# Layer statistics on ScalarE instead of VectorE in a selective scan with a mixture of experts, with three loads and stores and one sum moved

## The chip, the core and the metric

The kernel runs on one core of a Trainium2 chip. The metric is the device time of one execution, in microseconds (us). The engines are TensorE (PE in the profile, PEld for its weight loads), VectorE (DVE), ScalarE (ACT), GpSimd (POOL) and SyncE (SP), which here only issues DMAs. Each engine works through its own list of instructions in order, and the engines wait for each other by semaphores.

## What is computed

For x of 4096 tokens by 512 channels, float32:

```python
x = x + attn(layernorm(x))      # selective scan, 16 states a channel
x = x + ffn(layernorm(x))       # 8 experts, the best 2 of each token

# layernorm:  (x - mean) / sqrt(var + 1e-5) over the 512 channels
# attn(u):    x_dbl = u @ x_proj.T;  delta = softplus(x_dbl[:128] @ dt_proj.T + bias)
#             h_t = exp(delta_t * A) * h_{t-1} + delta_t * u_t * B_t
#             y_t = sum over states of h_t * C_t, plus u_t * D
# ffn(z):     router logits of the rms-normed z, softmax, top 2;
#             down(gelu(gate(z)) * up(z)) of the two chosen experts, weighted
```

## The kernel before

**Chunks and steps.** The tokens are cut into 8 chunks of 512 (4 blocks `t` of 128). A chunk has 64 steps `s`: 16 states times 4 blocks `k` of 128 channels, one step for each scan instruction. Every engine's list is written out by hand over `st`, the step counted through all chunks (512 scan steps, then a tail): for each step, an engine emits what falls on it.

In a step ACT makes the decay exp(delta A) for two steps ahead (`decay`, into two PSUM banks), POOL the drive delta u B (`drive`, into a ring of 8 buffers `dbu`), DVE scans (`scan`), PE transposes the scanned states back to tokens (`transpose_h`, 5 steps behind, into two banks), and DVE adds them, times C, onto `x1` (`accumulate`, 6 steps behind). In chunks 0, 1 and the start of 2, half of the blocks are instead scaled by ACT (`scale`) and summed by PE (`add_up`).

**Prologue and epilogue.** During the steps of chunk c two more chunks are served. `prologue` prepares chunk c + 1: SP loads `x_in` (`load_x` at `SP_XIN`), DVE takes mean and variance (`stats`, `aggregate`, from `DV_ST` = 12 on), POOL turns them into a scale and a shift (`inverse_root` at `GP_R`), ACT normalizes (`norm_x`), PE transposes and projects, ACT makes softplus in two parts (`softplus_1`, `softplus_2`, from `AC_Z` on), and POOL finishes delta and delta u (`time_step`, `times_u`). POOL also writes the base x + u D into `x1` (`skip`, `residual`, from `GP_BASE` on); `skip` waits until the store of the chunk that had this half of `x1` has landed (`x1_stored`). `epilogue` finishes chunk c - 1: mean and variance of `x1` (from `dv_st` = 3 on), `norm_x1`, the router, the sorting of the rows into regions of the experts in HBM, and the store of `x1` (`store_x1` at `sp_x1`).

**Expert tiles.** The sorted rows are worked off in 71 tiles of 128 rows, from step 36 of chunk 2 on. For a tile PE transposes the rows (`transpose_rows`), multiplies by gate and up (8 pieces) and by down (4 pieces, `down`); ACT copies (`copy_xT`), makes gelu (which loads another activation table before and the old one after) and weighs (`weigh`); DVE multiplies gate and up (`gate`). `piece_step` lays the pieces on steps by a budget: `room(s)` is what PE has free in step s, in passes (a piece is 2 passes), and the 8 tiles of a chunk (25 passes each) are spread in proportion to it. What is left after the last scan step runs in the tail. SP loads w_gu (2 MB, two buffers), w_down (1 MB, one buffer up to tile 36, then two) and the rows, each at a step of `gate_up_at`, `down_at` and `rows_at`; `load_down` waits until the tile before has finished with the buffer. `spread_b`, also on SP, spreads a row of B over the partitions, 12 steps ahead.

The ring of four PSUM banks for everything else is dealt out at build time (`take_turn`); `full` and `taken_away` are the waits on it.

## Time and profile before

| | |
|---|---|
| Time, median of 3 runs | 1496.84 us (1488.23 to 1497.01) |
| The profiled run's own time | 1494.94 us |
| Its span, first to last instruction | 1493.2 us |
| Busy, share of the span | PE 88%, DVE 72%, POOL 68%, PEld 65%, ACT 58% |
| First scan to last scan | 34 to 1147 us |
| Tail (expert tiles alone) | 1147 to 1493 us |
| Granted TensorE clock, mean | 0.958 |
| Moved by DMA | 333 MB, mean 223 GB/s |

The shares are means over stages with different limits: DVE is busy nine tenths of the time up to 1147 us and hardly at all after it. The row of DMA in the profile's 40 slices goes from 0.2 to 0.3 early to 0.9 in the tail. The rows that the prediction uses are cut by stage.

### The profile page before, as it was taken

The numbers are of one execution on the slowest core, as the hardware profiler recorded it, in microseconds if no ns is written. First come the engines' busy times: TensorE is split into PE (matmuls) and PEld (weight loads), VectorE is DVE, ScalarE is ACT, GpSimd is POOL, SyncE is SP. The second block draws the span as 40 slices with busy tenths as digits, with TensorE's granted clock in tenths as the row PEclk, the third lists the DMA queues.
The fourth block names the chain that finished last, engine by engine and source line by source line (L and its number), as shares of the span: only waits on it lengthen the run. The fifth ranks groups of instructions, "written<-read, shape, count | busy, mean of one in ns | idle before, by whom it ended". The sixth has DMA issues, their size and how long they took to land. (4 is left out here: it accounts for less than half of the span.)

```text
span 1493.2 us, 24974 instructions
## 1 busy us (share of the span) xinstructions
PE 1316.1 (88%) x8222; PEld 977.7 (65%) x8222; DVE 1069.6 (72%) x1545; ACT 873.1 (58%) x1367; POOL 1015.3 (68%) x904
## 2 busy tenths in 40 slices
PE   4687786568989998999899989998979989999996
PEld 2344443336777677767776777676757778888874
DVE  2998997999989999999899989997999200000000
ACT  4677666645765676567656765675555433434432
POOL 4999979969966998699769976997683521111111
PEclk9798899888999999999999999999999999999998
DMA  3112220334697869786978697768786899999994
GB/s 108 49 32 72 71 86 30 99 145 154 211 295 228 256 222 302 246 257 220 322 226 257 217 305 243 254 219 273 251 285 204 285 354 348 338 330 338 327 337 127
DMA packets 152337, 333.00 MB, mean 223 GB/s; under 512 B 31312, under 2 KB 31824, under 8 KB 152208
## 3 DMA queue, kind: packets, MB, share of 16 engines
q1 hardware_dynamic: 136144, 293.31, 57.4%
q0 software_dynamic: 16064, 38.09, 11.1%
q8 instruction: 66, 1.08, 0.3%
q14 instruction: 63, 0.52, 0.1%
HBM read 284.36 MB, written 47.00 MB: 222 GB/s over the span
## 5 line engine op out<-in xcount | busy, mean ns | idle before, releaser
L569 POOL TENSOR_TENSOR dbu<-du,brep 128x512 f32<-128x512 f32 x512 | 674.5, 1434 | 97.6 <-DVE h L881 81.9
L881 DVE TENSOR_TENSOR_SCAN h<-bank,state,dbu 128x512 f32<-128x512 f32 x512 | 647.3, 1272 | 37.5 <-ACT bank L725 31.0
L1190 PEld LDWEIGHTS bank<-xT,w_gu 128*128 128x128 f32 x4544 | 532.6, 192 | 48.8 <-issue 48.8
L725 ACT ACTIVATE bank<-delta,a_neg 128x512 f32<-128x512 f32 x512 | 352.5, 690 | 340.1 <-DVE h L881 337.9
L1190 PE MATMUL bank<-xT,w_gu 128*128 128x128 f32 x4544 | 548.7, 276 | 0.4 <-issue 0.4
L1126 PEld LDWEIGHTS bank<-ident,h 128*128 128x128 f32 x2048 | 248.1, 147 | 256.6 <-DVE x L897 82.8
L1126 PE MATMUL bank<-ident,h 128*128 128x128 f32 x2048 | 330.4, 287 | 95.9 <-DVE x L897 70.4
L897 DVE SCALAR_TENSOR_TENSOR x<-bank,ct,x 128x512 f32<-128x512 f32 x440 | 320.1, 728 | 34.0 <-PE bank L1126 33.7
L598 POOL DMA_INDIRECT out<-ysb,aux x71 | 112.3, 1582 | 286.2 <-ACT ysb L786 223.9
L993 DVE TENSOR_TENSOR act<-act,bank 128x512 f32<-128x512 f32 x71 | 48.5, 683 | 287.1 <-PE bank L1190 287.1
L1202 PE MATMUL bank<-w_down,act 128*128 128x512 f32 x432 | 216.4, 617 | 26.3 <-issue 24.7
L1202 PEld LDWEIGHTS bank<-w_down,act 128*128 128x128 f32 x432 | 74.3, 196 | 78.6 <-issue 76.6
L786 ACT ACTIVATE ysb<-bank,aux 128x512 f32<-128x512 f32 x71 | 48.4, 682 | 116.2 <-PE bank L1202 116.2
L774 ACT ACT_TABLE_LOAD x71 | 91.1, 1283 | 1.3
L780 ACT ACT_TABLE_LOAD x71 | 91.1, 1283 | 1.2
L553 POOL DMA_INDIRECT sorted_rows<-rows,slot x64 | 64.3, 1005 | 37.9 <-DVE slot L950 27.6
L1136 PE MATMUL bank<-xt,ident 128*128 128x512 f32 x144 | 86.0, 683 | 0.0
L771 ACT COPY xT<-bank 128x512 f32<-128x512 f32 x71 | 41.3, 581 | 58.9 <-PE bank L1178 58.9
L778 ACT ACTIVATE act<-bank 128x512 f32<-128x512 f32 x71 | 42.4, 597 | 48.0 <-PE bank L1190 47.5
L1202 PE MATMUL bank<-delta,act 128*128 128x512 f32 x136 | 63.7, 606 | 3.6 <-issue 3.6
L1178 PE MATMUL bank<-ident,xt 128*128 128x128 f32 x284 | 43.8, 277 | 9.6 <-ACT act L778 6.6
L739 ACT ACTIVATE xt<-bank,ct 128x512 f32<-128x512 f32 x72 | 48.4, 673 | 5.1 <-PE bank L1126 5.1
(136 smaller groups left out, 924.8 us busy)
## 6 DMA issues: line engine op xcount, KB each, us to landing
w_gu<-expert_weights SPq DMA_DIRECT2D x71, 2048.0 KB, 9.6
w_down<-expert_weights SPq DMA_DIRECT2D x54, 1024.0 KB, 8.8
brep<-b_rows SPq DMA_DIRECT2D x127, 256.0 KB, 5.3
xt<-sorted_rows SPq DMA_DIRECT2D x71, 256.0 KB, 7.5
delta<-expert_weights SPq DMA_DIRECT2D x17, 1024.0 KB, 9.8
x_in<-x SPq DMA_DIRECT2D x8, 1024.0 KB, 7.9
out<-x SPq DMA_DIRECT2D x8, 1024.0 KB, 12.1
aux<-sorted_rows SPq DMA_DIRECT2D x142, 0.5 KB, 6.2
```

Of the source, the lines that this page charges most:

```text
L553: gp.indirect_dma_start(out=sorted_rows, out_offset=bass.IndirectOffsetOnAxis(ap=slot[:, k // TOP_K, k % TOP_K:k % TOP_K + 1], axis=0), in ...
L569: gp.tensor_tensor(dbu[:, st % BR], du[:, c % 2, k], brep[:, m % BRR], ALU.mult).then_inc(S["dbu_ready"], 1)
L598: gp.indirect_dma_start(out=out, out_offset=bass.IndirectOffsetOnAxis(ap=aux[:, g % AUXR, 0:1].bitcast(I32), axis=0), in_=ysb[:, g % 2], i ...
L725: nc.scalar.activation(da[st % DAR][:], delta[:, c % 2, k], ACT.Exp, scale=a_neg[:, k, n:n + 1])\
L774: nc.scalar.preload_act_table_set("gelu_apprx_tanh_and_others")
L780: nc.scalar.preload_act_table_set("natural_log_exp_and_others")
L881: V.tensor_tensor_scan(h[:, m % HG, k], da[st % DAR][:], dbu[:, st % BR], state[:, n, k:k + 1], ALU.mult, ALU.add).then_inc(S["scan_done"], 1)
L897: V.scalar_tensor_tensor(x1[:, c % 2, t], hT[q % HTR][:], ct[:, c % 2, t, n:n + 1], x1[:, c % 2, t], ALU.mult, ALU.add).then_inc(S["acc_do ...
L1126: last = nc.tensor.transpose(hT[q % HTR][:, k * P:(k + 1) * P], h[:, m % HG, k, t * P:(t + 1) * P], ident[:])
L1136: last = nc.tensor.matmul(ring_bank("y", c, t)[:], ident[:], xt[:, t], start=n == 0, stop=n == states(c) - 1)
L1190: last = nc.tensor.matmul(ring_bank(what, g)[:, j * P:(j + 1) * P], w_gu[:, g % 2, k, half * H + j * P:half * H + (j + 1) * P], xT[:, g % ...
L1202: last = nc.tensor.matmul(ring_bank("o", g)[:], act[:, g % 2, k, :], down_w[b][:, k, :], start=k == 0, stop=k == KB - 1)
```

## The change

Mean and variance go from DVE to ACT: for each block one ACTIVATE (Copy, scaled) adds up the mean in its accumulator and a second one (Square, with the mean as bias) the variance. Their full outputs are written to `xn` and `rows`, which are overwritten later. The scales differ by a power of the width, which `inverse_root` takes into account. ACT does the first at steps 12 to 16 (`AC_ST`) and the second at steps 3 to 7 (`ac_st`); DVE keeps the statistics of chunk 0's input.

Beside it: w_down is loaded in halves, the first as soon as the first two pieces of `down` before are done; `load_x` goes from step 2 to step 54 of the chunk before, and `store_x1` from step 7 to 33; the base of chunks 1 and 2 is made by PE (x through the identity, u through a diagonal of D, kept in a part of `w_gu` that is not in use yet) and copied by ACT, at steps 56 to 60; the four time-step products, their softplus and their delta start at steps 44, 45 and 54 instead of 47, 48 and 57 and come every third step instead of every second; `room` has no more terms for DVE's statistics.

```diff
-        EPI = dict(dv_st=3, sp_x1=7, gp_r=14, ac_n=12, gp_rms=15, ...
+        EPI = dict(ac_st=3, sp_x1=33, gp_r=14, ac_n=12, gp_rms=15, ...
-        SP_XIN, DV_ST, GP_R, AC_XN, PE_U, AC_U = 2, 12, 24, 22, 29, 30
+        SP_XIN, AC_ST, GP_R, AC_XN, PE_U, AC_U = 54, 12, 24, 22, 29, 30
-        PE_Z, AC_Z, GP_DELTA, GP_BASE = 47, 48, 57, 42
+        PE_Z, AC_Z, GP_DELTA, GP_BASE = 44, 45, 54, 42
+        PE_BASED, PE_BASE, AC_BASE = 2, 56, 57
...
-            passes += 1.9 * (s - at["dv_st"] in range(TB)) + 1.9 * (s - DV_ST in range(TB))
-            passes -= 2 * (s in range(PE_Z, PE_Z + 2 * KB, 2)) + 1 * (s == PE_CT) + 1 * (s == at["pe_lg"])
+            passes -= 2 * (s in range(PE_Z, PE_Z + 3 * KB, 3)) + 1 * (s == PE_CT) + 1 * (s == at["pe_lg"])
...
-        down_at = {FIRST_SLOT if g == 0 else piece_step[g, PIECES - 1] + 1 if g <= TWO else piece_step[g - 1, PIECES - 1] + 2: g
-                   for g in range(TILES)}
+        for g in range(TILES):
+            for half in range(2):
+                if g == 0:
+                    asked = FIRST_SLOT
+                elif g <= TWO:
+                    asked = piece_step[g, DOWN + KB // 2 * (half + 1) - 1] + 1
+                else:
+                    asked = piece_step[g - 1, PIECES - 1] + 2
+                down_at.setdefault(asked, []).append((g, half))
...
+        def base_made(eng, c, t):
+            if 1 <= c <= PE_BASED:
+                taken_away(eng, "base", c, t)
+            else:
+                eng.wait_ge(S["base_ready"], bases(c) + t + 1)
...
             def load_x(c):
-                wait(sp, "base_ready", c * TB)
+                if c >= 1:
+                    for t in range(TB):
+                        base_made(sp, c - 1, t)
...
+                    before = g - 1 if g <= TWO else g - 2
+                    if half:
+                        full(sp, "o", before)
+                    else:
+                        sp.wait_ge(S["down_half"], before + 1)
...
+            load_x(1)
...
-                    if s == SP_XIN:
-                        load_x(c)
+                    if s == SP_XIN and c < LAST:
+                        load_x(c + 1)
...
+            def mean(which, c, t, src, out, signal):
+                nc.scalar.activation(out, src, ACT.Copy, scale=float(DM) ** -1.5, accum_out=mv[:, which, t, 0:1]).then_inc(S[signal], 1)
+            def variance(which, c, t, src, out, signal, ready):
+                ac.wait_ge(S[signal], (c - (which == 0)) * TB + t + 1)
+                nc.scalar.activation(out, src, ACT.Square, bias=mv[:, which, t, 0:1], scale=-float(DM) ** -0.5,
+                                     accum_out=mv[:, which, t, 1:2]).then_inc(S[ready], 1)
+            def stats_x(c, i):
+                if i == 0:
+                    ac.wait_ge(S["x_in_done"], (c + 1) * 16)
+                    ac.wait_ge(S["stats_ready"], c)
+                    base_made(ac, c - 1, TB - 1)
+                if i < TB:
+                    mean(0, c, i, x_in[:, i], xn[:, i], "mean_ready")
+                if i > 0:
+                    variance(0, c, i - 1, x_in[:, i - 1], xn[:, i - 1], "mean_ready", "var_ready")
...
+            def copy_base(c, t):
+                full(ac, "base", c, t)
+                if t == 0 and c >= 2:
+                    ac.wait_ge(S["x1_stored"], c * 16)
+                nc.scalar.copy(x1[:, c % 2, t], ring_bank("base", c, t)[:]).then_inc(free("base", c, t), 1)
...
-                    if s in range(at["dv_st"] + 1, at["dv_st"] + 1 + TB):
-                        aggregate(1, s - at["dv_st"] - 1, "var2_ready")
-                    if s in range(at["dv_st"], at["dv_st"] + TB):
...
+            def base(c, t):
+                to = begin("base", c, t)
+                nc.tensor.matmul(to[:], ident[:], x_in[:, t], start=True, stop=False)
+                for k in range(KB):
+                    last = nc.tensor.matmul(to[:, k * P:(k + 1) * P], u[:, k, t * P:(t + 1) * P], d_diag[:, k], start=False,
+                                            stop=k == KB - 1)
+                ended(last, "base", c, t)
...
-                    pe.wait_ge(w_down_in[b], (n + 1) * 16)
                     taken_away(pe, "up", g)
+                if k % (KB // 2) == 0:
+                    pe.wait_ge(w_down_in[b][k // (KB // 2)], (n + 1) * 16)
...
+                if k == KB // 2 - 1:
+                    last.then_inc(S["down_half"], 1)
```

## Rows read from the trace of the kernel before

**Rows 1.** Windows, chunks 0, 1, 4, 7: us, then busy (x instructions), PEclk, DMA share, GB/s

```profile
33.90:140.40 106.50, 79.96 (x338) 44.19 (x338) 100.50 (x105) 80.18 (x144) 100.42 (x85) 0.87 0.19 52
140.40:264.20 123.80, 93.21 (x395) 50.15 (x394) 109.80 (x147) 82.39 (x148) 112.43 (x103) 0.89 0.22 71
...
553.10:701.70 148.60, 140.97 (x945) 109.07 (x945) 138.08 (x201) 99.01 (x159) 125.75 (x110) 0.99 0.79 256
...
999.80:1146.80 147.00, 130.45 (x892) 102.65 (x890) 134.35 (x193) 84.07 (x130) 101.89 (x87) 0.98 0.79 253
```

**Rows 2.** Timeline of DVE, steps 3 and 4 of chunk 4: start us, duration us

```profile
561.19 0.68 DVE L862 BATCH_NORM_STATS2 st<-x 128x6 f32<-128x512 f32 x1
561.79 1.26 DVE L881 TENSOR_TENSOR_SCAN h<-bank,state,dbu 128x512 f32<-128x512 f32 x1
562.97 0.72 DVE L897 SCALAR_TENSOR_TENSOR x<-bank,ct,x 128x512 f32<-128x512 f32 x1
563.62 0.17 DVE L866 BATCH_NORM_AGGREGATE mv<-st 128x2 f32<-128x6 f32 x1
563.71 0.66 DVE L862 BATCH_NORM_STATS2 st<-x 128x6 f32<-128x512 f32 x1
```

**Rows 3.** Waits of DVE in chunk 4: total us, times, longest us

```profile
DVE h L881 <- ACT bank L725: 3.7, 4, 2.5
DVE x L897 <- PE bank L1126: 3.7, 5, 1.7
```

**Rows 4.** Waits of DVE, chunks 0 (one row), 1 (two), 2 and 7 (one each)

```profile
DVE h L881 <- ACT bank L725: 4.7, 7, 1.4
...
DVE h L881 <- ACT bank L725: 7.7, 6, 4.2
DVE h L881 <- POOL dbu L569: 5.1, 7, 1.1
...
DVE x L897 <- PE bank L1126: 4.2, 3, 2.2
...
DVE x L897 <- PE bank L1126: 8.9, 3, 7.5
```

**Rows 5.** Timeline of ACT in chunk 4, two places: a gelu, and a softplus

```profile
581.92 1.28 ACT L774 ACT_TABLE_LOAD   x1
...
585.13 0.69 ACT L725 ACTIVATE bank<-delta,a_neg 128x512 f32<-128x512 f32 x1
585.76 1.51 ACT L749 ACTIVATE rows<-x,nmr,rstd 128x512 f32<-128x512 f32 x2
...
671.39 0.69 ACT L710 ACTIVATE delta<-bank,bdt 128x512 f32<-128x512 f32 x1
671.96 0.63 ACT L713 ACTIVATE zabs<-zabs 128x512 f32<-128x512 f32 x1
672.48 0.70 ACT L725 ACTIVATE bank<-delta,a_neg 128x512 f32<-128x512 f32 x1
```

**Rows 6.** Lines, whole span: busy us, mean ns | idle before

```profile
L743 ACT COPY state<-h 128x4 f32<-128x4 f32 x128 | 23.5, 184 | 0.0
```

**Rows 7.** Windows, steps 4 to 7 of chunk 4, columns as in rows 1

```profile
561.80:571.80 10.00, 7.49 (x63) 6.95 (x62) 10.00 (x18) 6.73 (x10) 8.90 (x7) 1.00 1.07 357
```

**Rows 8.** Waits of PE in `down`, chunk 4, then chunk 7

```profile
PE bank L1202 <- issue: 4.0, 2, 2.5
...
PE bank L1202 <- issue: 5.8, 1, 5.8
```

**Rows 9.** Loads of w_down in chunk 4 (line 477), from issue to landing

```profile
DMA to landing us min/median/max: 5.4/8.3/11.0
```

**Rows 10.** Timeline of PE in the tail: the row transposes of two tiles running

```profile
1230.91 0.60 PE L1178 MATMUL bank<-ident,xt 128*128 128x128 f32 x4
...
1241.93 0.60 PE L1178 MATMUL bank<-ident,xt 128*128 128x128 f32 x4
```

**Rows 11.** Timeline of PE at the start of chunk 1: a 512-wide product

```profile
141.36 1.02 PE L1136 MATMUL bank<-xt,ident 128*128 128x512 f32 x2
```

More of the change, by code:

```diff
@@ L169, in selective_scan_moe_kernel @@
         brep_in = [sem(f"brep_in{i}") for i in range(BRR)]
-        w_down_in = [sem(f"w_down_in{i}") for i in range(2)]
+        w_down_in = [[sem(f"w_down_in{i}_{half}") for half in range(2)] for i in range(2)]
         w_gu_in = [sem(f"w_gu_in{i}") for i in range(2)]
@@ L359, in selective_scan_moe_kernel @@
                         take_turn(st, st - s + AC_U + 2 * k, "u", c, k)
+                if s - PE_BASE in range(TB) and c <= PE_BASED:
+                    take_turn(st, st + AC_BASE - PE_BASE, "base", c, s - PE_BASE)
                 for what, first, last in (("rk", PE_RK, AC_RK), ("cb", PE_CB, AC_CB), ("ct", PE_CT, AC_CT)):
@@ L394, in taken_away, with bases @@
             eng.wait_ge(ring_free[b], n + 1)
+        def bases(c):
+            return TB * (c - PE_BASED if c > PE_BASED else 0)
+        def base_made(eng, c, t):
[3 more added lines that the diff above has]
+                eng.wait_ge(S["base_ready"], bases(c) + t + 1)
         class Chain:
@@ L462, in load_gate_up @@
                 wait(sp, "tables", batch_of(g))
+                if g == 1:
+                    full(sp, "base", PE_BASED, TB - 1)
                 if g >= 2:
@@ L467, in load_gate_up, with load_down @@
                   .then_inc(w_gu_in[g % 2], 16)
-            def load_down(g):
+            def load_down(g, half):
                 b, n = down_buffer(g)
@@ L517, in _ @@
                     load_gate_up(gate_up_at[st])
-                if st in down_at:
-                    load_down(down_at[st])
+                for g, half in down_at.get(st, ()):
+                    load_down(g, half)
             sp.wait_ge(S["x1_stored"], 16 * (NC + 1))
@@ L672, in norm_x, with stats_x1 @@
                     ac.wait_ge(S["stats_ready"], c + 1)
-                    wait(ac, "base_ready", c * TB)
+                    if c >= 1:
+                        base_made(ac, c - 1, TB - 1)
                 nc.scalar.activation(xn[:, t], x_in[:, t], ACT.Identity, bias=nmr[:, 0, t:t + 1],
                                      scale=rstd[:, 0, t:t + 1]).then_inc(S["xn_ready"], 1)
+            def mean(which, c, t, src, out, signal):
[8 more added lines that the diff above has]
+                    ac.wait_ge(S["stats_ready"], c)
+                    base_made(ac, c - 1, TB - 1)
+                if i < TB:
+                    mean(0, c, i, x_in[:, i], xn[:, i], "mean_ready")
+                if i > 0:
+                    variance(0, c, i - 1, x_in[:, i - 1], xn[:, i - 1], "mean_ready", "var_ready")
+            def stats_x1(c, i):
+                if i == 0:
+                    wait(ac, "rms_ready", c)
+                    ac.wait_ge(S["rows_out"], rows_sent(c - 1))
+                if i < TB:
+                    ac.wait_ge(S["acc_done"], adds((c + 1) * UNITS - TB + i + 1))
+                    if c < EARLY and i < HALF:
+                        taken_away(ac, "y", c, i)
+                    mean(1, c, i, x1[:, c % 2, i], rows[:, i, 0:DM], "mean2_ready")
+                if i > 0:
+                    variance(1, c, i - 1, x1[:, c % 2, i - 1], rows[:, i - 1, 0:DM], "mean2_ready", "var2_ready")
             def copy_u(c, k):
@@ L829, in _ @@
                 if c is not None:
+                    if s - at["ac_st"] in range(TB + 1):
+                        stats_x1(c, s - at["ac_st"])
                     for t in parts(s, at["ac_n"], max(2, at["per"])):
@@ L839, in _ @@
                 if c is not None:
+                    if s - AC_ST in range(TB + 1):
+                        stats_x(c, s - AC_ST)
                     for t in range(TB):
@@ L842, in _ @@
                             norm_x(c, t)
+                    if s - AC_BASE in range(TB) and c <= PE_BASED:
+                        copy_base(c, s - AC_BASE)
                     if s in range(AC_U, AC_U + 2 * KB, 2):
@@ L859, in _, with first_stats, first_aggregate @@
             own = Chain(dv, "vec_own")
-            def stats(which, src, t):
-                own.did(V.bn_stats(st6[:, which, t], src))
-            def aggregate(which, t, signal):
+            def first_stats(t):
+                own.did(V.bn_stats(st6[:, t], x_in[:, t]))
+            def first_aggregate(t):
                 own.so_far()
-                last = V.bn_aggr(mv[:, which, t], st6[:, which, t])
-                if t == TB - 1:
-                    last.then_inc(S[signal], 1)
-                else:
-                    own.did(last)
+                V.bn_aggr(mv[:, 0, t], st6[:, t]).then_inc(S["var_ready"], 1)
             def scan(st):
@@ L1209, in _ @@
             for k in range(KB):
-                last = nc.tensor.matmul(to[:, k * P:(k + 1) * P], ones[:], h[:, 0, 0, k * P:(k + 1) * P], start=True, stop=True)
+                last = nc.tensor.matmul(to[:, k * P:(k + 1) * P], ones[:], d_diag[:, k], start=True, stop=True)
             ended(last, "d")
@@ L1251, in _ @@
                         transpose_c(c)
-                    if s in range(PE_Z, PE_Z + 2 * KB, 2):
-                        time_rank(c, (s - PE_Z) // 2)
+                    if s - PE_BASE in range(TB) and c <= PE_BASED:
+                        base(c, s - PE_BASE)
+                    if s in range(PE_Z, PE_Z + 3 * KB, 3):
+                        time_rank(c, (s - PE_Z) // 3)
                 for g, r in pieces_at.get(st, ()):
```

77 lines of the change are left out of this document (33 added, 44 removed).

## The prediction

> **What bounds the kernel now.** I read the stage windows first, cut at every 64th scan (one chunk). Chunks 3 to 6 take about 149 us each; in chunk 4 VectorE (DVE) is busy 138.08 of 148.60 us, TensorE (PE) 140.97, ScalarE (ACT) 99.01, GpSimd (POOL) 125.75 [rows 1]. PE's busy time is modelled, so I price it otherwise: a tile of the expert stage starts every 11.02 us in the tail [rows 10], where nothing else runs on PE, and is 25 passes in the planner's unit: 0.441 us a pass. A chunk gives PE 64 passes of `transpose_h`, 43.5 of projections and routing, and 8 x 25 of tiles: 307.5 x 0.441 = 135.6 us. So PE has some 13 us of slack a chunk.
>
> The timeline of DVE shows why DVE sets the pace: scan, accumulate, scan, each starting before the last one's end. A scan holds DVE for 1.18 us, an accumulate 0.65; a step is 1.83 us, and a `bn_stats` beside it costs 0.60, a `bn_aggr` 0.09 [rows 2]. What is left is waits: in chunk 4 3.7 us for the decays of ACT and 3.7 us for transposes of PE [rows 3]; elsewhere as in [rows 4].
>
> The transposes are late because PE stands in `down`: it waits 4.0 us there in chunk 4 and 5.8 us in chunk 7 [rows 8]. That is w_down, which lands up to 11.0 us after its issue where 5.4 us is possible [rows 9]; it happens in steps 4 to 8, where the DMA engines are full (share 1.07) [rows 7]: `load_x` (1 MB) was issued at step 2, `store_x1` (1 MB) at step 7.
>
> **The change part by part.** Negative is time saved.
>
> *Statistics off DVE.* Per tile 0.60 + 0.09 = 0.69 us [rows 2]; 8 tiles a chunk: -5.5 us, 4 tiles in chunks 0 and 7: -2.8.
>
> *Statistics onto ACT.* Neither instruction is in the trace. A mean is an ACTIVATE with an immediate scale; the nearest (`L713`) holds ACT for 672.48 - 671.96 = 0.52 us. A variance has one pointer operand; the nearest (`L710`) holds it 0.57 us [rows 5]. Reading the accumulator out is not shown. Below it could be nothing, since no row excludes that; above, a whole small ACT instruction that overlaps nothing, 0.184 us [rows 6]. I take half, 0.1, since ACT instructions overlap their neighbours: a pair is 0.62 + 0.67 = 1.29 us a tile.
>
> By the Trainium skill's page "VectorE: DVE Perf Modes" (section "Two Vector instructions with no wait between them") an op that writes out its accumulator is two instructions, which is said of VectorE. If ScalarE did the same and nothing overlapped, the 0.184 would hold, and the sum below would be about 9 us worse; no row here shows it.
>
> Is this hidden? ACT must give the decay of scan s+2 after scan s. A scan and a decay take 1.26 + 0.69 us and two steps 3.66, so ACT may be 1.7 us late (1.1 in chunks 0 to 2, where half the accumulates are elsewhere and a step is 1.5 us). Working the new costs through the planner's loop puts gelu at steps 3, 10, 19, 28, 31, 39, 52 and 60 of chunks 3 to 6. A gelu with its two table loads is 585.13 - 581.92 = 3.21 us, a `norm_x1` 0.7 [rows 5].
> Steps 3 and 4: ACT 2 x 0.63 + 3.21 + 1.9 = 6.4, DVE 3.7; 2.7 - 1.7 = 1.0 us of stall.
> Steps 12 to 19: 8 decays 5.0, four pairs 5.2, four `norm_x1` 2.8, five copies 2.5, one `weigh` 0.6, one gelu 3.2: 19.3 us. DVE 8 x 1.83 + a gate of 0.6 = 15.2. 4.1 - 1.7 = 2.4 us of stall.
> So ACT gives back 3.4 of the 5.5 us. In chunk 0 it is, at steps 12 to 16, 5 x (0.63 + 0.29 for half a `scale`) + 5.2 = 9.8 us of ACT against 7.5 of DVE, less 1.1: 1.2. In chunks 1 and 2 four `norm_x1` and two copies (3.8) fall on the same steps, so 5.0 there and 1.2 for x1: 6.2. In chunk 7 1.0.
>
> *x, x1 and w_down.* 2 MB leave steps 2 to 12 of every chunk, and the first half of w_down is asked for one piece earlier. The new plan has `down` at steps 0, 5 to 7 and 13 to 15 where it was at 0 to 2, 6 to 7 and 13 to 14, so the load between two tiles gets 8 to 12 us. Of DVE's 3.7 us of waits on PE I take -3.0 in chunks 3 to 6, -6.2 of 8.9 in chunk 7, -1.0 of 4.2 in chunk 2 [rows 3, 4]. Bounds: nothing, and all of it. The added DMA issue costs SP 0.5 us a tile, and SP waits for others anyway.
> `store_x1` at step 33 is new ahead of POOL's `skip`, which waits for `x1_stored` at step 42, and POOL runs up to 8 dbu buffers ahead. Queued behind that wait are the `drive`s that feed DVE's scans. A store issued some 3 steps early lands about when POOL comes there; I take 0, at worst 1.5 us in each of 6 chunks.
> `load_x` at step 54 makes SP wait in chunks 0 and 1 for ACT's copy of the base at step 60; behind it stands `spread_b`, issued 12 steps ahead: 0.
>
> *Softplus spread to every third step.* ACT had a pair of `softplus` in two steps. I take -3.5 of the 4.7 us in chunk 0, -6.0 of 7.7 in chunk 1 [rows 4] (its longest, 4.2 us, is ACT waiting for POOL's delta), -1.1 of 3.7 in chunks 3 to 6 [rows 3], where a gelu still falls at step 52.
>
> *Base of two chunks by PE.* POOL is busy 112.43 of 123.80 us in chunk 1 and DVE waits 5.1 us for it [rows 1, 4]: -5.1. In chunk 0 (POOL 100.42 of 106.50) it only makes room, or POOL would be the next bound. On PE a tile is a 512-wide product (1.02 us for its two instructions [rows 11], some 0.9 once it overlaps its neighbours) and four 128-wide ones (two passes, 0.9): 1.8 us on four steps that already hold 0.9, against 1.5 us of DVE. 4 x (2.7 - 1.5) = 4.8 us, less the step or so by which PE may lag: +2.5 in each of chunks 0 and 1 (bounds 0 and 4.8).
>
> *Planner.* The stretch from step 36 on now holds 0.360 of a chunk's room instead of 0.329; chunk 2 so gets 0.25 tile more and the tail less: 0.25 x 11.02 = -2.7 us. PE's 135.6 us are now near the new chunk of 142: I add +1.0 a chunk in 3 to 6.
>
> **Sum.** Chunk 0: -2.8 + 1.2 - 3.5 + 2.5 = -2.6. Chunk 1: -5.5 + 6.2 - 5.1 - 6.0 + 2.5 = -7.9. Chunk 2: -5.5 + 6.2 - 1.0 = -0.3. Chunks 3 to 6: 4 x (-5.5 + 3.4 - 3.0 - 1.1 + 1.0) = -20.8. Chunk 7: -2.8 + 1.0 - 6.2 = -8.0. Tail -2.7. Together -42.3 us. The profiled run took 1494.94 us (span 1493.2, 1.7 around it); 1494.94 - 42.3 = 1452.6, and 1.9 us more if set against the median of 1496.84. I say 1452.
>
> **The rivals.**
> *ACT hides it.* The accumulator is free and the peaks are absorbed by waits that DVE has anyway: 3.4 x 4 + 1.2 + 6.2 x 2 + 1.0 = 28 us are not given back: 1424. For it: ACT is idle 49 us in chunk 4 [rows 1]. Against: the peaks are where gelu is.
> *POOL or PE becomes the bound.* The wait for `x1_stored` costs its 9 us, PE's base 4.8 instead of 2.5 twice, PE leaves 2 us more a chunk: +9 + 4.6 + 8: 1474. For it: in chunk 4 PE's slack shrinks from 13 to 7 us.
> *The moves do nothing.* w_down's halves land when the whole did, the store and x only crowd other steps: +12 + 6.2 + 1 = 19 us lost; with the same ACT peaks at the higher price of the readout (0.184 instead of 0.1, 112 times: +9) and the base's 4.6, 1485: within the noise of no change.
> *Slower: the accumulator readout.* ACT is in order, and each of the 112 statistics in the scan phase sits ahead of a decay. If an accumulating ACTIVATE costs x more than I took and ACT is the limit there, the loss is 112 x: the gain is gone at x = 0.38 us, and it is 1% slower at 0.52. At 0.6 us: 1452 + 67 = 1519. Against it: a small ACT instruction takes 0.184 us in all [rows 6].
>
> **How the numbers follow.** Forecast 0.50, ACT hides it 0.15, POOL or PE 0.16, the moves do nothing 0.11, slower 0.08. Faster by over 1% (below 1482; 1% is about what a measurement can tell from no change): the first three but for a few hundredths, and nothing of the rest: 0.78. Within 1%: 0.13. Slower: 0.09. The range goes from just below the second case, 1420, to the fourth, 1485; the forecast's own is 1438 to 1466.
>
> **What would show it.** Per chunk windows: chunks 3 to 6 at about 143 us, chunk 1 at 116, chunk 7 at 139, chunk 0 at 104. DVE's waits on ACT should rise in steps 4 to 9 and 16 to 20 by 3 us a chunk, DVE's waits on PE fall below 1, and PE's wait in `down` vanish. ACT's accumulating rows should take about 0.63 and 0.70 us, with at most a small row behind them. If ACT's windows in steps 12 to 19 are full and longer than 18 us, the fifth case holds; if POOL waits at `skip` over 2 us, the third. The prediction is wrong if DVE was not what chunks 3 to 6 waited for.

## The result, and the profile after

The kernel after takes 1457.03 us (median of four runs, 1456.64 to 1457.78); the kernel before, run beside it, 1493.28 us. The ratio is 0.9763 with a 95% interval of 0.9739 to 0.9788: faster by 2.4%, and 5.0 us above the forecast of 1452. The profiled run took 1456.64 us (span 1454.9), 38.3 us less than the 1494.94 of before.

The stage windows of after, cut like [rows 1] at every 64th scan; these are chunks 0, 1, 2, 4, 7 and the tail. The columns are the stretch, its length, the busy time of PE, PEld, DVE, ACT and POOL with their instructions, the granted clock, the DMA share and GB/s:

```profile
33.30:139.70 106.40, 81.66 (x377) 46.77 (x378) 98.14 (x97) 86.49 (x164) 94.25 (x79) 0.92 0.13 42
139.70:257.20 117.50, 97.59 (x436) 55.49 (x434) 104.43 (x131) 93.30 (x184) 101.64 (x94) 0.90 0.22 73
257.20:396.10 138.90, 105.69 (x582) 73.24 (x581) 127.07 (x173) 94.18 (x176) 115.02 (x104) 0.88 0.47 157
538.50:682.10 143.60, 139.82 (x943) 110.24 (x942) 134.19 (x186) 108.60 (x190) 127.36 (x111) 0.99 0.83 264
968.60:1106.20 137.60, 129.59 (x906) 103.87 (x907) 132.31 (x186) 88.97 (x145) 102.62 (x88) 1.00 0.84 274
1106.20:1454.90 348.70, 326.44 (x2191) 264.94 (x2189) 31.76 (x83) 136.68 (x169) 65.44 (x55) 0.98 0.92 305
```

Against [rows 1] chunk 4 went from 148.6 to 143.6 us; DVE is busy 3.9 us less in it (138.08 to 134.19), ACT 9.6 more (99.01 to 108.60). The groups of ACT by line show the new instructions (out<-in, shapes, count | busy us, mean ns | idle before them):

```profile
L720 ACT ACTIVATE rows<-x,mv 128x512 f32<-128x512 f32 x32 | 22.8, 714 | 0.0
L716 ACT ACTIVATE rows<-x 128x512 f32<-128x512 f32 x32 | 19.9, 623 | 2.3 <-DVE x L982 2.2
L720 ACT ACTIVATION_READ_ACCUMULATOR rows<-x,mv 128x1 f32 x32 | 6.1, 189 | 0.0
L716 ACT ACTIVATION_READ_ACCUMULATOR rows<-x 128x1 f32 x32 | 6.0, 188 | 0.0
```

The readout of the accumulator is an instruction of its own, 0.19 us long. How long it holds ACT is seen in ACT's timeline, steps 12 to 16 of chunk 4 (start, duration):

```profile
570.44 0.61 ACT L716 ACTIVATE xn<-x_in 128x512 f32<-128x512 f32 x1
570.96 0.19 ACT L716 ACTIVATION_READ_ACCUMULATOR xn<-x_in 128x1 f32 x1
571.05 0.71 ACT L720 ACTIVATE xn<-x_in,mv 128x512 f32<-128x512 f32 x1
571.66 0.19 ACT L720 ACTIVATION_READ_ACCUMULATOR xn<-x_in,mv 128x1 f32 x1
571.75 0.67 ACT L801 ACTIVATE bank<-delta,a_neg 128x512 f32<-128x512 f32 x1
```

From start to start: 0.52, 0.09, 0.61, 0.09, so a pair of statistics is 1.31 us of ACT. Last, the waits of chunk 4 on DVE and PE (total, times, longest), where [rows 3] and [rows 8] stood before:

```profile
DVE h L959 <- ACT bank L801: 4.0, 7, 1.2
DVE x L975 <- PE bank L1197: 2.0, 6, 0.9
PE bank L1274 <- DMA w_down<-expert_weights: 2.6, 3, 1.2
```

All lengths used below are of this kind, first scan to first scan, in us; "3 to 6" is the mean of those four chunks, the tail is from the last scan's end:

| kernel | chunk 0 | 1 | 2 | 3 to 6 | 7 | tail | median | ratio to before (95%) |
|---|---|---|---|---|---|---|---|---|
| before | 106.6 | 123.8 | 139.0 | 149.1 | 146.9 | 346.5 | 1493.28 | |
| after | 106.4 | 117.5 | 139.0 | 143.1 | 137.5 | 348.7 | 1457.03 | 0.974 to 0.979 |
| after, statistics on VectorE | 107.6 | 116.4 | 138.9 | 143.7 | 138.2 | 347.7 | 1459.05 | 0.977 to 0.980 |
| after, loads back | 106.5 | 117.4 | 138.7 | 143.0 | 137.1 | 348.8 | 1456.31 | 0.975 to 0.978 |
| after, softplus every 2nd step | 107.3 | 117.1 | 139.4 | 145.9 | 136.4 | 353.3 | 1472.64 | 0.986 to 0.989 |
| after, base on GpSimd | 106.9 | 125.6 | 137.7 | 143.7 | 137.2 | 348.9 | 1465.49 | 0.981 to 0.986 |
| after, old room | 106.4 | 117.6 | 137.0 | 151.7 | 137.9 | 354.3 | 1496.12 | 1.002 to 1.006 |
| after, narrow statistics | 105.5 | 113.8 | 136.6 | 140.8 | 136.6 | 346.7 | 1435.54 | 0.961 to 0.965 |
| after, half `down` | 106.4 | 117.5 | 138.9 | 141.6 | 136.1 | 322.7 | 1422.77 | one run |
| before, new room | 106.6 | 123.8 | 140.2 | 149.7 | 143.0 | 349.5 | 1497.03 | 1.001 to 1.005 |
| before, statistics on ScalarE | 106.9 | 125.6 | 137.4 | 147.4 | 141.8 | 352.4 | 1489.05 | 0.997 to 1.000 |
| before, statistics and room | 105.3 | 124.8 | 140.1 | 146.2 | 142.2 | 350.6 | 1483.30 | 0.992 to 0.996 |
| after, x statistics at 23, norm at 30 | 107.5 | 114.9 | 142.8 | 150.8 | 136.9 | 351.4 | 1490.91 | 0.998 to 1.001 |
| after, x statistics at 23, norm at 28 | 109.5 | 117.3 | 146.3 | 146.0 | 136.8 | 346.7 | 1475.00 | 0.986 to 0.991 |

Each ratio is to runs of the kernel before beside that kernel; their medians go from 1489.3 to 1493.3 us, so two rows that differ by less than some 4 us are not told apart by their times.

### The profile page after: what moved, and what is told of

It reads as the page before. It is cut to its first block, busy times and chain, and to the rows that moved or that the text cites. A ratio compares the mean times of both kernels' runs of the same rounds, so it can differ in the third digit from the quotient of the medians.

```text
span 1454.9 us, 25693 instructions
## 1 busy us (share of the span) xinstructions
PE 1312.9 (90%) x8302; PEld 988.8 (68%) x8302; DVE 1037.4 (71%) x1425; ACT 948.4 (65%) x1615; POOL 994.1 (68%) x888
## 4 chain that ended last, share of the span: by engine, by line
PE 52%; DVE 12%; POOL 10%; issue 9%; ACT 9%; DMA 5%; SPq 2%; DVEq 0%; POOLq 0%; ACTq 0%
PE bank L1261 25%; PE bank L1274 11%; POOL dbu L605 8%; PE bank L1197 7%; DVE h L959 4%; DVE x L975 3%; DMA w_down<-expert_weights 3%; PE bank L1226 2%; PE bank L1164 2%; PE bank L1157 2%; ACT bank L801 2%; PE bank L1186 1%; PE bank L1249 1%; DMA brep<-b_rows 1%; ACT rows L825 1%
## 5 line engine op out<-in xcount | busy, mean ns | idle before, releaser
L1261 PE MATMUL bank<-xT,w_gu 128*128 128x128 f32 x4544 | 557.1, 277 | 13.9 <-ACT u L832 9.0
L1197 PE MATMUL bank<-ident,h 128*128 128x128 f32 x2048 | 325.0, 285 | 72.5 <-DVE x L975 47.8
L1274 PE MATMUL bank<-w_down,act 128*128 128x512 f32 x432 | 208.0, 597 | 7.8 <-DMA w_down<-expert_weights 7.0
L1207 PE MATMUL bank<-xt,ident 128*128 128x512 f32 x144 | 81.5, 650 | 0.0
```

The lines of the kernel that those rows point to most:

```text
L1197: last = nc.tensor.transpose(hT[q % HTR][:, k * P:(k + 1) * P], h[:, m % HG, k, t * P:(t + 1) * P], ident[:])
L1207: last = nc.tensor.matmul(ring_bank("y", c, t)[:], ident[:], xt[:, t], start=n == 0, stop=n == states(c) - 1)
L1261: last = nc.tensor.matmul(ring_bank(what, g)[:, j * P:(j + 1) * P], w_gu[:, g % 2, k, half * H + j * P:half * H + (j + 1) * P], xT[:, g % ...
L1274: last = nc.tensor.matmul(ring_bank("o", g)[:], act[:, g % 2, k, :], down_w[b][:, k, :], start=k == 0, stop=k == KB - 1)
```

## The experiments

**The statistics back on VectorE.** From after, the two helpers of ACT are not called and DVE has its four `bn_stats` and `bn_aggr` at steps 3 and 12 again:

```diff
-                        stats_x1(c, s - at["ac_st"])
-                        stats_x(c, s - AC_ST)
+                    if s in range(at["ac_st"], at["ac_st"] + TB):
+                        own.did(V.bn_stats(st6[:, t], x1[:, c % 2, t]))
+                    if s in range(AC_ST, AC_ST + TB):
+                        own.did(V.bn_stats(st6[:, s - AC_ST], x_in[:, s - AC_ST]))
```

> The kernel after with only the statistics back on VectorE (bn_stats, bn_aggr); loads, softplus spacing, base and planner stay as after. By the prediction's sum the move is worth 5.5 us of VectorE a chunk less 3.4 us that ScalarE gives back, so chunks 3 to 6 should be 2.1 us longer each, chunk 0 1.6 longer, chunks 1 and 2 0.7 shorter, chunk 7 1.8 longer: +10.4 us in the chunks. In the tail, where ScalarE's statistics of the last chunk delay the x2 transposes by 3.3 us, it should gain 5 to 8. Together +2 to +6: 1459 to 1463. Rival 'ScalarE hides it': all 38.6 us of VectorE come back in the chunks, +30 in all: 1487. Rival 'the moves alone make the gain': no longer, 1450 or below.

Measured 1459.05: +2.0. Chunks 3 to 6 +0.6 each, chunk 0 +1.2, chunk 1 -1.1, chunk 7 +0.7, tail -1.0. Its interval, 0.977 to 0.980, overlaps that of after, 0.974 to 0.979. So the title's edit by itself is worth next to nothing at the end of the change, and "ScalarE hides it" falls: had it, 30 us would have come back. By stretch its two halves differ. In chunks 3 to 6, steps 0 to 7, where the statistics of x1 are made, are 1.2 to 1.9 us shorter with ScalarE's than with VectorE's (17.0 against 18.8 in chunk 4); steps 12 to 27, after those of x begin, are 0.7 to 1.4 us longer (37.6 against 36.2). No run moves one half alone.

**The loads back.** `load_x` at step 2, `store_x1` at step 7, and both halves of w_down asked for together:

```diff
-        SP_XIN, AC_ST, ... = 54, 12, ...          sp_x1=33
+        SP_XIN, AC_ST, ... = 2, 12, ...           sp_x1=7
-                    asked = piece_step[g, DOWN + KB // 2 * (half + 1) - 1] + 1
+                    asked = piece_step[g, PIECES - 1] + 1
-                        sp.wait_ge(S["down_half"], before + 1)
+                        full(sp, "o", before)
```

> The kernel after with x loaded at step 2, x1 stored at step 7 and the two halves of w_down asked for together, after the last product of the tile before, as before the change. The prediction's sum: VectorE's waits on TensorE come back, 3.0 us in each of chunks 3 to 6, 6.2 in chunk 7, 1.0 in chunk 2: +19 us, 1476, with TensorE's wait for w_down in `down` at 4 us a chunk again and the issue of w_down to its landing up to 11 us. Rival 'the moves do nothing': 1457 +- 3. Rival: they cost, since the store before POOL's `skip` costs 7.4 us in chunk 2 and 2.0 in chunk 3: 1448.

Measured 1456.31, no difference from after (1457.03). The waits of chunk 4 with the loads back:

```profile
DVE x L974 <- PE bank L1196: 2.4, 7, 0.8
PE bank L1273 <- DMA w_down<-expert_weights: 6.2, 4, 2.4
```

TensorE's wait for w_down is back, from 2.6 to 6.2 us, as expected; DVE's wait for TensorE goes only from 2.0 to 2.4. In this schedule the wait costs nothing; the paragraph on statistics and room shows one in which the loads do pay.

**Softplus on every second step.** `PE_Z, AC_Z, GP_DELTA` = 47, 48, 57 and a spacing of 2 in the lists, in the planner too.

```diff
-        PE_Z, AC_Z, GP_DELTA, GP_BASE = 44, 45, 54, 42
+        PE_Z, AC_Z, GP_DELTA, GP_BASE = 47, 48, 57, 42
```

> The kernel after with softplus on every second step from step 48 again (z at 47, POOL's delta at 57). By the prediction's sum VectorE waits for ScalarE 3.5 us more in chunk 0, 6.0 in chunk 1 and 1.1 in each of chunks 3 to 6: +13.9, 1471. Rival: the spread has only moved the wait (VectorE's new 2.69 us at step 48 of chunks 0 and 1, where z at step 44 stands ahead of the transposes): chunk 0 no longer than after, chunk 1 up by 2 to 3, 1457 to 1462.

Measured 1472.64: +15.6 where the sum said +13.9, but elsewhere: chunk 0 +0.9 and chunk 1 -0.4 (9.5 expected together), chunks 3 to 6 +2.7 each (1.1 expected), tail +4.6. In chunk 4 the excess is at steps 12 to 15 (10.2 us instead of 9.5), 20 to 23 (8.7 instead of 8.1) and 52 to 55 (10.5 instead of 9.5). Only the last holds softplus; working the planner's loop through, the old spacing also moves a gelu from step 10 to 11.

In chunks 0 and 1 the spread moved the wait instead of removing it. The waits of DVE and ACT in after at 106 to 115 us (within steps 45 to 49 of chunk 0):

```profile
DVE h L959 <- ACT bank L801: 2.9, 2, 2.7
ACT xt L815 <- PE bank L1197: 2.0, 1, 2.0
```

ACT's `scale` stands waiting for `transpose_h`, and the decays stand behind `scale`. Steps 44 to 47 of chunk 0 take 8.8 us in after and in the run with the base on GpSimd, 6.2 in before and in this run; at steps 48 to 63 the spread saves 3.5 us of this run's 31.2.

**The statistics alone.** The other side: the kernel before with the statistics on ACT and nothing else (w_down in two halves asked for together). Against after:

```diff
-        SP_XIN, AC_ST, ... = 54, 12, ...          sp_x1=33
+        SP_XIN, AC_ST, ... = 2, 12, ...           sp_x1=7
-        PE_Z, AC_Z, GP_DELTA, GP_BASE = 44, 45, 54, 42
+        PE_Z, AC_Z, GP_DELTA, GP_BASE = 47, 48, 57, 42
-        PE_BASED, PE_BASE, AC_BASE = 2, 56, 57
+        PE_BASED, PE_BASE, AC_BASE = 0, 56, 57
+            passes += 1.9 * (s - 3 in range(TB)) + 1.9 * (s - 12 in range(TB))
```

> The kernel before with the statistics on ScalarE and nothing else of the change (loads, softplus spacing, base on GpSimd, the planner's room as before). By the prediction's sum: chunks 3 to 6 -2.1 each, chunk 0 -1.6, chunks 1 and 2 +0.7 each, chunk 7 -1.8; the tail +3 to +8 by ScalarE's late statistics of the last chunk: 1486 to 1492, within 0.5% of before. Rival 'ScalarE hides it': -38.6 + 5: 1460, so that the other parts would be worth nothing. Rival 'softplus two steps apart and the new statistics collide': slower than before, 1500.

Measured 1489.05, 3.4 us below the 1492.41 beside it (ratio 0.9973 to 0.9995): as expected in sum. Chunks 3 to 6 are shorter by 1.7 each, chunk 7 by 5.1 (1.8 expected), the tail is longer by 5.9.

**The base on GpSimd.** POOL makes the base of chunks 1 and 2 too.

```diff
-        PE_BASED, PE_BASE, AC_BASE = 2, 56, 57
+        PE_BASED, PE_BASE, AC_BASE = 0, 56, 57
```

> The kernel after with the base of all chunks on GpSimd, as before. By the prediction's sum VectorE waits 5.1 us for POOL in chunk 1 again and 2.5 us less for TensorE in each of chunks 0 and 1: +0.1, 1457. Rival 'GpSimd is full there': without the room in chunk 0 its queue is late in chunk 1 and the chunk loses more, 6 to 9 us: 1464. Rival 'TensorE's base costs more than it saves': 1453.

Measured 1465.49: +8.5, as the rival "GpSimd is full there" had it. Chunk 1 is 125.6 us, 8.1 longer, with DVE's waits for POOL at 5.1 us as in [rows 4] and for ACT at 12.0 instead of 10.5. TensorE's base costs less than taken: steps 60 to 63 of chunk 0 are 6.8 us without it and 7.9 with it.

**Narrow statistics.** Each mean and variance over 64 columns:

```diff
+        NARROW = 64
...
-                    mean(0, c, i, x_in[:, i], xn[:, i], "mean_ready")
+                    mean(0, c, i, x_in[:, i, 0:NARROW], xn[:, i, 0:NARROW], "mean_ready")
...
```

> The kernel after with every mean and variance of ScalarE taken over 64 of the 512 columns: the same instructions and readouts in the same places, each about 0.4 us shorter, some 3.2 us of ScalarE less in each of chunks 1 to 6, where 10.8 are new. If ScalarE gives back what the prediction took (3.4 us a chunk in 3 to 6, 6.2 in chunks 1 and 2, 1.2 in chunk 0), most of it goes: chunks 3 to 6 -2.5 each, chunks 1 and 2 -4 each, 1457 - 19 - 2 in the tail: 1436. If it gives back what the waits after show (about 2 us in steps 12 to 22): chunks 3 to 6 -1 to -1.5, 1450. Rival 'another engine sets the pace now, ScalarE's statistics are hidden': 1455 to 1457.

Measured 1435.54: -21.5, where the prediction's give-back said 1436. Chunks 1 and 2 -3.7 and -2.4, chunk 0 -0.9, chunks 3 to 5 -3.1 on average, chunk 6 nothing (2.4 gained at steps 12 to 19 there too, 2.5 lost at steps 0 to 3). In chunk 4 steps 12 to 15 take 8.4 us instead of 9.5 and steps 16 to 19 7.3 instead of 9.1: 2.9 us. Steps 4 to 7 stay at 9.3, so the statistics of x1 are not what they wait for. The windows of steps 12 to 19, in after and then with narrow statistics, columns as above:

```profile
562.90:581.50 18.60, 16.40 (x111) 14.10 (x111) 15.76 (x18) 18.36 (x39) 15.41 (x17) 0.91 0.87 261
552.10:567.80 15.70, 15.37 (x115) 12.86 (x113) 15.34 (x18) 15.33 (x39) 13.71 (x14) 1.00 0.77 243
```

ACT is busy 18.36 of 18.60 us in after, and DVE's busy time hardly differs. So ScalarE does give back part of what it took over, at steps 12 to 19: 2.9 us in chunk 4, 2.4 in chunks 3, 5 and 6.

**Half of `down`.** Each `down` product over 256 of 512 columns, so that half of y is not computed.

```diff
-                last = nc.tensor.matmul(ring_bank("o", g)[:], ..., down_w[b][:, k, :], ...)
+                last = nc.tensor.matmul(ring_bank("o", g)[:, 0:DM // 2], ..., down_w[b][:, k, 0:DM // 2], ...)
```

> The kernel after with the `down` products over 256 of 512 columns, so half of y is not computed: TensorE needs about 4 passes a tile less, 8 x 4 x 0.44 = 14 us of the chunk's 135.6. The tail's tiles go from 11.02 to about 9.3 us each. In chunks 3 to 6: if TensorE sets the pace now (need 135.6 of 143 us plus its own waits) they shrink by 5 us or more each, to 138; if VectorE sets it (busy 134 and its waits), only its waits on TensorE can go, 3.9 us in chunk 4: -1 to -3 each; if ScalarE: none.

Measured in one run 1422.77. The tail falls by 26.0 us, its tiles 10.0 us apart and not 9.3; chunks 3 to 6 fall by 1.5 on average (+0.3, -2.2, -2.1, -2.1), although TensorE is busy about 10 us less in chunk 4 (129.50). TensorE does not set the pace of the chunks.

**The old room.** One line, in the planner only; no instruction is added or taken away, the pieces of the tiles stand at other steps.

```diff
             passes = 4.3 - 1
+            passes += 1.9 * (s - 3 in range(TB)) + 1.9 * (s - 12 in range(TB))
```

> The kernel after with the planner's room for VectorE's statistics in steps 3 to 6 and 12 to 15 back (1.9 passes each), so the tiles' pieces are placed nearly as before while VectorE has none of the work. The prediction's planner term: -2.7 in the tail by 0.25 tile, and what the new placing does for w_down: +3 to +6, 1461. Rival 'the placing is what chunks 3 to 6 gained, since pieces at steps 3 to 15 meet ScalarE's statistics': chunks 3 to 6 +3 each, 1470. Rival 'no part of it': 1457.

Measured 1496.12: +39 us, the whole gain and more, and far beyond each expectation. Chunks 3 to 6 are 8.6 us longer on average: 3.3 to 3.8 at steps 12 to 19, 3.9 to 4.9 at steps 40 to 63. Worked through the planner's loop, gelu stands at steps 4, 11, 17, 26, 31, 40, 53 and 61 of a chunk instead of 3, 10, 19, 28, 31, 39, 52 and 60. The waits of chunk 4, first steps 8 to 20 (563.8 to 594.2 us), then steps 40 to 52:

```profile
DVE h L960 <- ACT bank L802: 5.8, 4, 2.5
...
POOL x L624 <- DMA out<-x: 7.7, 1, 7.7
DVE h L960 <- POOL dbu L606: 3.9, 4, 2.4
```

In after the first of these is 1.9 us and there is no wait of DVE for POOL. So two things: the gelu of step 17 stands among x's statistics and the `norm_x1` (steps 12 to 19 take 21.9 us instead of 18.6), and POOL's `skip` waits 7.7 us for the store of x1, with the `drive`s behind it (steps 44 to 47 take 11.6 us instead of 9.2). The store lands later because of its place in SP's list, as the timelines of SP in chunk 4 show, here and then in after:

```profile
630.44 0.56 SPq L496 DMA_DIRECT2D w_gu<-expert_weights  x1
631.05 0.62 SPq L477 DMA_DIRECT2D out<-x  x1
```

```profile
613.99 0.63 SPq L476 DMA_DIRECT2D out<-x  x1
622.07 0.56 SPq L495 DMA_DIRECT2D w_gu<-expert_weights  x1
```

The old places put a load of w_gu at step 32, ahead of the store at step 33, and SP stands 6.2 us in the wait for its buffer; the new places put that load behind the store. So the store is issued 84.4 us into the chunk instead of 75.3 and lands at 100.1 instead of 89.0; in chunks 3 to 6 `skip` waits 7.1 to 8.1 us for it, in after 2.0 at most. The kernel before has the load at step 32 too, but its store at step 7. No run moved the store alone within these places, so how much of the 39 us this is stays a reading of the rows.

**The new room alone**, on the kernel before.

```diff
-            passes += 1.9 * (s - at["dv_st"] in range(TB)) + 1.9 * (s - DV_ST in range(TB))
```

> The kernel before with one edit: the planner no longer counts VectorE's statistics as room for TensorE in steps 3 to 6 and 12 to 15; VectorE still makes them. By the prediction's sum this is the planner term alone: -2.7 in the tail, and the new places of `down` (5 to 7, 13 to 15) give the w_down load more time: 1484 to 1490. Theory 'the places are the gain, whoever makes the statistics' (the kernel after lost 39 us with the old places): chunks 3 to 6 -4 to -8 each, 1460 to 1475. Theory 'the places matter only together with ScalarE's statistics (a gelu at step 17 on top of the statistics of steps 12 to 16) and the late store before POOL's `skip`': 1487 to 1493, as before.

Measured 1497.03, ratio 1.0010 to 1.0046: slightly slower. Chunk 7 gains 3.9 us, chunks 3 to 6 lose 0.6 each: DVE's wait for ACT falls from 3.7 to 2.0 us in chunk 4 and its wait for TensorE rises from 3.7 to 7.6, TensorE standing 5.1 us ahead of `down` in steps 8 to 20. The places are no gain by themselves. (With the old softplus spacing, which `room` counts too, they are not quite those of after: a gelu stands at step 11 instead of 10.)

**Statistics and room**, the kernel before with both: the diff of the statistics alone without its last line.

```diff
-            passes += 1.9 * (s - 3 in range(TB)) + 1.9 * (s - 12 in range(TB))
```

> The kernel before with the statistics on ScalarE and the planner's room that goes with it; loads, softplus spacing and base as before. Added up from the runs so far (after 1457; softplus back +15.6, base back +8.5, loads back 0): 1481. Theory 'the places collide with ScalarE's statistics wherever they are old': the step from the run with the statistics alone (1489) is -8 or more, with chunks 3 to 6 some 2 us shorter each, gone from ScalarE's waits in steps 8 to 24. Theory 'the old places only hurt through the late store and the new softplus spacing': 1489, no step.

Measured 1483.30, near the 1481 added up; the step from the statistics alone, 5.8 us, lies between the two theories. Chunks 3 to 6 are 1.2 us shorter than with the statistics alone: in chunk 4 steps 16 to 19 go from 9.9 to 7.4 us, but steps 12 to 15 from 12.2 to 12.7, where TensorE waits 4.6 us for w_down and DVE 3.9 for TensorE. Here the loads have something to remove, and a run above shows it: the one with softplus on every second step differs from this one in the loads and the base alone, and the base is an edit of chunks 1 and 2. The waits of chunk 7, in this run, then in that one, which has no wait for w_down there:

```profile
DVE x L974 <- PE bank L1196: 6.1, 5, 4.4
PE bank L1273 <- DMA w_down<-expert_weights: 3.7, 1, 3.7
```

```profile
DVE x L975 <- PE bank L1197: 0.2, 1, 0.2
```

Chunk 7 falls from 142.2 to 136.4 us. With the loads back but the new spacing it takes 137.1: either edit takes the wait away, so undoing one of them shows nothing there.

**The statistics of x later.** From after, `AC_ST` 12 to 23, with `norm_x` at step 30 and the transposes from 32; in the tail the last chunk's statistics on DVE.

```diff
-        SP_XIN, AC_ST, GP_R, AC_XN, PE_U, AC_U = 54, 12, 24, 22, 29, 30
+        SP_XIN, AC_ST, GP_R, AC_XN, PE_U, AC_U = 54, 23, 32, 30, 32, 33
```

> The kernel after with two edits that act in different stretches. In the chunks the statistics of x move from steps 12 to 16 to steps 23 to 27, where VectorE makes the routing table and ScalarE is busy 13 of 27 us (norm_x at 30, the transposes of xn from 32): ScalarE is full in steps 12 to 19 (18.1 of 18.6 us in chunk 4) while VectorE is busy 15.7 of them, so if ScalarE gives the gain back there, chunks 3 to 6 lose 1.5 to 2.5 us each, chunks 1 and 2 2 to 3 each. In the tail the last chunk's statistics of x1 are made by VectorE, idle by then: if ScalarE's 5.9 us there cost TensorE 3.3 us before the x2 transposes and 5.0 us before tile 47, the tail falls by 8 us. Together 1437 to 1441. If ScalarE is not the limit in steps 12 to 19, only the tail: 1449; if the tail's stalls are GpSimd's scatters, 1446 or 1454.

Measured 1490.91: the theory missed by 50 us. Steps 12 to 19 of chunk 4 did fall, from 18.6 to 16.2 us; but steps 28 to 35 rose from 24.5 to 33.1. DVE's `table` at step 30 holds the scans, ACT stands 9.7 us in the decays behind it, `norm_x` stands behind those, and TensorE waits 4.7 us for xn. Moving the transposes also moved the planner's places by a step. And `table` itself is longer, for the reason found in the next run: `t_i<-cnt` takes 1.52 us instead of 0.88, `t_exp<-e_f` 1.99 instead of 0.16, `dr<-dr` 2.04 instead of 0.21, 4.3 of the 8.6 us.

**The same with `norm_x` ahead of the table**, and the planner's room left as in after:

```diff
+        SP_XIN, AC_ST, GP_R, AC_XN, PE_U, AC_U = 54, 23, 30, 28, 31, 32
-            passes -= 1 * (s in range(PE_U, PE_U + 2 * KB, 2)) + ...
+            passes -= 1 * (s in range(29, 29 + 2 * KB, 2)) + ...
```

> The kernel after with the statistics of x at steps 23 to 27 as in the run before, but norm_x at 28 and 29, ahead of VectorE's table at step 30 (POOL's root at 30, the transposes of xn from 31), and with the planner's room left as in after, so that gelu and `down` stay at their steps; the last chunk's statistics of x1 by VectorE as before. Theory: the run before lost at steps 28 to 36, where norm_x stood behind the table (TensorE waited 4.7 us for xn, VectorE's gate 4.8 for TensorE), and by gelu and `down` moved one step; with both gone the relief of steps 12 to 19 remains: chunks 3 to 6 -2 to -2.9 each (narrow statistics gave -2.9 in chunk 4), chunks 1 and 2 -2 to -3, tail -1 (VectorE's statistics there gave -1.0 in the first run): 1441 to 1447. Rival 'ScalarE is as full in steps 23 to 27 as it was in 12 to 16' (11.4 of the 11 us): 1455 to 1460. Rival 'any move of a step breaks the fit': over 1470.

Measured 1475.00, 28 us above what was expected. In chunk 4 steps 12 to 19 take 15.7 us, 2.9 less, just as with the narrow statistics, and steps 28 to 31 take 21.6 instead of 16.0. No wait accounts for it: DVE's waits in chunk 4 are fewer than in after, and its busy time is 139.08 us instead of 134.19. The cause stands in its timeline, at `table`:

```profile
622.63 2.04 DVE L1054 TENSOR_SCALAR t_exp<-e_f 1x8 int32<-1x8 f32 x1
...
625.15 2.05 DVE L1059 TENSOR_TENSOR dr<-dr 1x64 f32<-1x64 f32 x1
...
627.63 1.97 DVE L1064 TENSOR_SCALAR taken<-excl 1x8 f32<-1x8 f32 x1
```

In after the same three are:

```profile
613.06 0.16 DVE L1053 TENSOR_SCALAR t_exp<-e_f 1x8 int32<-1x8 f32 x1
...
613.70 0.21 DVE L1058 TENSOR_TENSOR dr<-dr 1x64 f32<-1x64 f32 x1
...
614.35 0.15 DVE L1063 TENSOR_SCALAR taken<-excl 1x8 f32<-1x8 f32 x1
```

That is 5.5 us of the 5.6. And on POOL, in this run, at the same time, with its longest wait in the chunk ahead of it:

```profile
POOL nmr L563 <- ACT xn L721: 13.2, 1, 13.2
...
623.36 1.27 POOL L605 TENSOR_TENSOR dbu<-du,brep 128x512 f32<-128x512 f32 x1
...
625.82 1.29 POOL L605 TENSOR_TENSOR dbu<-du,brep 128x512 f32<-128x512 f32 x1
...
628.29 1.28 POOL L605 TENSOR_TENSOR dbu<-du,brep 128x512 f32<-128x512 f32 x1
```

Each small DVE instruction ends within 0.1 us of the end of a `drive` (624.67 and 624.63, 627.20 and 627.11, 629.60 and 629.57). POOL's root now waits 13.2 us for the variance; POOL comes out of it late, at the moment when DVE makes the table, and catches up with its `drive`s, which DVE's small instructions wait for. In after only two `drive`s fall into the table, at its start (to 610.07 and 612.54 us; `t_i<-cnt` ends at 610.11 and took 0.88, `dr<-jrow` ends at 612.63 and took 1.91), then POOL waits 2.5 us for a buffer. Chunk 7 of this run, which prepares no next chunk and has no such root, has none of it: `t_exp<-e_f` takes 0.16 us there and the chunk 136.8 (137.5 in after). That these waits are what `table` lost is read from the rows; no run took the `drive`s out to prove it.

## Why the prediction was right, point by point

The time, the sign and the lengths of the chunks came out near the forecast; several reasons did not, and errors of opposite sign cancelled.

- **The chunks.** 3 to 6 fell by 24.0 us together (20.8 forecast), chunk 1 by 6.3 (7.9), chunk 2 by 0 (0.3), chunk 7 by 9.4 (8.0), chunk 0 by 0.2 (2.6). The tail rose by 2.2 (-2.7 forecast). In 3 to 6 the -5.2 a chunk was put together as -2.1 (statistics), -3.0 (loads), -1.1 (softplus) and +1.0 (planner); undone one at a time from after, the same four cost 0.6, -0.1, 2.7 and 8.6. That the sum came out is luck.
- **The signs.** Of the lengths named, chunks 3 to 6, 1 and 7 came out, chunk 0 did not (106.4, not 104). The waits did not come as named: in chunk 4 DVE's wait on ACT is 4.0 us after 3.7, not 3 more; its wait on PE 2.0, not below 1; PE's wait in `down` 2.6, not gone. And two signs meant for rivals came without the rival: ACT is full in steps 12 to 19 and these take 18.6 us (the sign of "slower", though the forecast's own sum has 19.3 us of ACT there), and POOL waits 7.4 us at `skip` in chunk 2 ("POOL or PE"), where DVE waits for no `drive`.
- **Statistics off DVE, -5.5.** The instructions were 0.6 and 0.09 us, as priced, but DVE's busy time fell by 3.9 only: the scans and accumulates of chunk 4 hold it 1.0 us longer together, from start to start, and one `ex<-ex,chosen` 0.5.
- **A pair on ACT, 1.29.** Measured 1.31. The readout holds ACT 0.09 us, where 0.1 was taken between 0 and 0.184. By the Trainium skill's page "VectorE: DVE Perf Modes" (section "Two Vector instructions with no wait between them") a VectorE op that writes out its accumulator is two instructions. The trace shows the same of ScalarE, `ACTIVATION_READ_ACCUMULATOR` with 0.188 to 0.194 us, but half of it overlaps. The "slower" rival, which needed 0.38 us more an instruction than was taken, falls: it is 0.01.
- **ACT's give-back, 3.4 a chunk.** The term that held best: 2.4 forecast at steps 12 to 19, and narrow statistics and the last run both got 2.4 to 2.9 back there. The 1.0 at steps 3 and 4 was wrong: steps 4 to 7 of chunk 4 take 9.3 us with narrow statistics too. In chunks 1 and 2, where 6.2 was taken, narrow statistics, which leave ACT some 0.4 of their time, get 3.7 and 2.4 back.
- **Loads and halves of w_down, -19.2.** The step that failed. "Of DVE's 3.7 us of waits on PE I take -3.0": TensorE's wait for w_down came back with the old loads (6.2 us in chunk 4), DVE's wait did not, and the time is the same. The wait was seen on the path in before, and I carried it over to a schedule in which it no longer lay there. Only with the old softplus spacing do the loads pay: 5.8 us in chunk 7, where 6.2 was forecast, but 0.3 in each of chunks 3 to 6 instead of 3.0 (in chunk 4 DVE's wait on PE falls there from 6.5 to 2.1 us and its wait on ACT rises from 3.8 to 6.8). Chunk 7's 9.4 us lie at steps 12 to 19 (24.8 to 15.7); no edit undone alone brings them back (136.4 to 138.2).
- **Softplus, -13.9.** The whole is worth 15.6 us at the end of the change, but chunks 0 and 1, where 9.5 were expected, gained 0.5 together: the wait moved from steps 52 to 63 to step 48. The gain is in chunks 3 to 6 and the tail, in part by the places, which the spacing moves too.
- **Base by TensorE, -5.1 + 5.0.** Worth 8.5 us. POOL's 5.1 in chunk 1 was right; TensorE's share was over-priced (1.1 us in chunk 0 where 2.5 was taken).
- **Planner, -2.7 + 4.** The most under-rated term. The old places cost 39 us with the rest of the change in, while the new ones bring nothing on the kernel before. The prediction worked out where gelu would stand, but did not price the plan against the old one, and by the rows of that run part of the 39 is the moved store, which the old places hold up.
- **The late store.** "I take 0, at worst 1.5 us in each of 6 chunks": 0 held in after for DVE, though POOL waited 7.4 us in chunk 2 and 2.0 in chunk 3; with the old places POOL waited 7 to 8 us in each of chunks 3 to 6 and DVE 3.9 in chunk 4. The bound was too narrow: the prediction asked when the store lands, not what stands ahead of it in SP's list.
- **The tail.** A quarter of a tile less was to save 2.7 us. Counted from the last scan's end and with tiles from 0, tile 43 does start earlier (2.3 us, before 6.1), but tile 45 later (39.1, before 37.9) and tile 47 too (66.3, before 65.9): the last chunk's own work comes first, and tile 47 waits in both kernels until its w_gu lands, 18.0 us after the issue in after and 19.3 in before, where the median of all is 9.4. Tile 47 then takes 12.6 us instead of 11.1, at a mean granted clock of 0.87 instead of 1.00, so in part at the lower of its two levels, after TensorE has stood 5.0 us (in before the lower clock, 0.71, falls on the `down` ahead of it, at 1207.0 to 1212.6 us). In after, then in before:

```profile
1172.40:1185.10 12.70, 12.61 (x77) 10.72 (x78) 0.69 (x1) 4.43 (x5) 3.09 (x2) 0.87 1.06 374
1212.60:1223.70 11.10, 11.03 (x76) 9.21 (x77) 0.69 (x1) 4.16 (x5) 1.53 (x1) 1.00 1.06 367
```

  TensorE's waits in the tail, in after, then with the statistics on DVE:

```profile
PE bank L1261 <- issue: 5.0, 1, 5.0
PE bank L1217 <- ACT rows L825: 3.3, 1, 3.3
```

```profile
PE bank L1277 <- issue: 5.8, 1, 5.8
PE bank L1233 <- ACT rows L825: 1.6, 1, 1.6
```

  ACT's statistics of the last chunk cost the x2 transposes 1.7 us; TensorE then waits 0.8 less ahead of tile 47, so the tail differs by 1.0.
- **What sets the pace after.** Relieving ACT by part of its statistics saves 2.3 us a chunk on average in 3 to 6, relieving TensorE of some 10 us of work 1.5, and giving DVE its statistics back costs 0.6: no one engine is the bound any more. "POOL or PE becomes the bound" did not happen in those chunks; POOL would have been it in chunk 1 without TensorE's base.

The undone edits add up to +64 us (2.0 - 0.7 + 15.6 + 8.5 + 39) for a gain of 36. The effects are not additive, and a sum of terms, each priced against the schedule before, could be right here only as a whole.
